# A graph layer on one core: the list of sources in the block kept in one byte, and one broadcast for two chunks

## The chip, the core and the metric

The kernel runs on one core of a Trainium2 chip. A core has TensorE (matmuls; the profile shows its weight loads apart, as PEld), VectorE (DVE), ScalarE (ACT), GpSimd (POOL) and SyncE (SP, which here only issues DMA transfers), and 16 DMA engines that all queues share. The metric is the device time of one execution in microseconds, as the median over runs.

## The reference

One layer of a graph network with attention, then a residual and a layer norm. `N` is 12500 nodes, `D` 128, the attention's width `A` 64, and there are 412500 edges, each with a source and a destination.

```python
q = (X @ Wq)[src]
k = (X @ Wk)[dst]
e = jnp.tanh(q + k)
scores = e @ Wphi
scores = scores - jnp.max(scores)
exp_scores = jnp.exp(scores)
denom = jax.ops.segment_sum(exp_scores, src, num_segments=N)
alpha = exp_scores / (denom[src] + 1e-09)
vy = (X @ Wy_w + Wy_b)[dst]
ve = e @ We
out = jax.ops.segment_sum(alpha[:, None] * (vy + ve), src, num_segments=N)
result = layernorm(x + out)
```

## The kernel before

The kernel has three parts. The first sorts the edges by the block of 128 nodes in which their source lies, and leaves a list of tiles of 128 edges each, so that all edges of a tile have their source in one block. The second, the main part, walks over the tiles. The third divides, adds the residual and normalizes.

At the end of the first part the list holds, for each edge, its destination's row in a table (keys and features, 192 numbers a row) and the number of its source within its block, 0 to 127. That last number is kept in two forms: `lo` (`src_in_block`), one column a tile, with the edges along the partitions; and `lolist` (`src_in_block_list`), in device memory, one row of 128 numbers a tile. `scalar_lists` converts the numbers (L1168, into `lows_b`), and `sync_lists` stores them (L1113, L1115).

The main part goes in steps of 4 tiles (`QUAD`); 4 steps are a chunk of 16 tiles (`CHUNK`). Some 822 steps run here. A step q passes through the engines so, each engine working at another step at the same moment, in an order that is written out by hand in `tensor_steps`, `scalar_steps` and `vector_steps`:

- GpSimd gathers the destinations' rows with 4 indirect DMAs (L1283) into a ring of 9 slots (`RING`). It waits for `totalled` of the step that had the slot before. Each 16th step, beginning with step 8, is left out: its rows were gathered during the sort (`ahead(q)`), and SP loads them (L1265).
- SP broadcasts the chunk's row of `lolist` to all 128 partitions (L1259, into `lob`, two buffers). It waits until VectorE has used the buffer.
- VectorE compares that broadcast row with the number of each partition (L1353, `turned_onehots`), which makes the transposed one-hots `ohT` of a whole chunk. This is done once a chunk, in the second step of the chunk before, behind the step's scores.
- TensorE picks each edge's query with a matmul of `ohT` (L1306) and raises `queried`.
- VectorE adds the three bf16 parts of the query (L1369) and the gathered key (L1373), ScalarE takes the tanh (L1328), VectorE the scores (L1382, L1384), and ScalarE makes weighted one-hots (L1332, L1338, L1346).
- TensorE sums the tile's edges into its block with a float32 matmul (L1317) and raises `totalled`; VectorE adds that to the block's running sums (L1406) and raises `accumulated`, for which the matmul of two steps later waits.

In a step s, VectorE does L1369 and L1373 of step s - 1, L1382 and L1384 of step s - 2, L1353 if s is the second of its chunk, and L1406 of step s - 4. TensorE does L1306 of step s and L1317 of step s - 3.

SP's program for the main part is `sync_steps`. For a chunk that begins with a step of rows gathered ahead, the broadcast is split in two, since the tiles of that step stand elsewhere in the list; the load of the rows follows one chunk later:

```python
e.wait_ge(onehots_T_made, c - LOB + 1)
for q0, n in [(q, 1), (q + 1, QUADS_PER_CHUNK - 1)] if ahead(q) else [(q, QUADS_PER_CHUNK)]:
    ...
b = q - QUADS_PER_CHUNK
if b >= 0 and ahead(b):
    if b >= RING:
        e.wait_ge(totalled, b - RING + 1)
    e.dma_start(slot[:, b % RING, :, 0:ROW], ...)
```

Of the kernel before, what the change touches and what calls it, by code (L numbers as in the profile page):

```python
# [4 lines left out]
PARTS = 128  # L5
COLS = 64
UNIT = 16
QUAD = 4
UNITS_PER_ROW = COLS // UNIT
CHUNK = 16  # L10
SORT_CHUNK = 28
QUADS_PER_CHUNK = CHUNK // QUAD
# [21 lines left out]
def gnn_program(nc, x, src, dst, Wq, Wk, Wphi, Wy_w, Wy_b, We, out):  # L34
    f32, i32, u32 = mybir.dt.float32, mybir.dt.int32, mybir.dt.uint32
    bf16, f16 = mybir.dt.bfloat16, mybir.dt.float16
    ALU, ACT, AX = mybir.AluOpType, mybir.ActivationFunctionType, mybir.AxisListType
# [9 lines left out]
    ROW = A + D  # L47
# [10 lines left out]
    NTS = -(-max_tiles // CHUNK) * CHUNK  # L58
# [15 lines left out]
    AHEAD_EVERY, AHEAD_AT = 16, 8  # L74
# [16 lines left out]
    ahead_rows = nc.dram_tensor("rows_gathered_ahead", (AHEAD_STEPS, PARTS, QUAD * ROW), f32).ap()  # L91
    lolist = nc.dram_tensor("src_in_block_list", (NTS, PARTS), bf16).ap()
# [3 lines left out]
    def sb(where, name, shape, dt):  # L96
        return where.enter_context(nc.sbuf_tensor(name, shape, dt))
# [4 lines left out]
    with ctx:  # L102
# [951 lines left out]
        sums = sb(main, "block_sums", [PARTS, NB * SUMS], f32)  # L1054
        lists = ExitStack()
        gidx = sb(lists, "dst_rows", [PARTS, NTS], i32)
        lo = sb(lists, "src_in_block", [PARTS, NTS], f32)
        RING, LOB = 9, 2
        FIRST = 5
        SCORES = 3  # L1060
        STEP_ROWS = QUAD * PARTS
        score = sb(lists, "scores", [PARTS, SCORES, CHUNK], f32)
        cmax = sb(lists, "chunk_max", [PARTS, NTS // CHUNK], f32)
        slot = sb(lists, "gathered", [PARTS, RING, QUAD, SLOT], f32)
        off = sb(lists, "src_distances", [PARTS, 2, QUAD, PARTS], bf16)
        lob = sb(lists, "src_in_block_rows", [PARTS, LOB, CHUNK * PARTS], bf16)
        ohT = sb(lists, "src_onehots_T", [PARTS, 2, CHUNK * PARTS], bf16)
# [3 lines left out]
        part0 = sb(lists, "partition_number_from_0", [PARTS, 1], f32)  # L1071
        rows_sb = sums[:, 0:-(-NTS // PARTS) * PARTS]
        lows_i = sums[:, -(-NTS // PARTS) * PARTS:2 * -(-NTS // PARTS) * PARTS].bitcast(i32)
        lows_b = sums[:, 2 * -(-NTS // PARTS) * PARTS:3 * -(-NTS // PARTS) * PARTS].bitcast(bf16)
# [15 lines left out]
        def ahead(q):  # L1090

            return q % AHEAD_EVERY == AHEAD_AT and q // AHEAD_EVERY < AHEAD_STEPS
# [126 lines left out]
        def lows_upto(c):  # L1219

            return sum(32 if ahead(k * QUADS_PER_CHUNK) else 16 for k in range(c % LOB, c + 1, LOB))

        assert AHEAD_EVERY % QUADS_PER_CHUNK == 0 and AHEAD_AT % QUADS_PER_CHUNK == 0
# [28 lines left out]
        def sync_steps(e, first, end, limit):  # L1252
            for q in range(-(-first // QUADS_PER_CHUNK) * QUADS_PER_CHUNK, min(end, limit), QUADS_PER_CHUNK):
                c = q // QUADS_PER_CHUNK
                if c >= LOB:
                    e.wait_ge(onehots_T_made, c - LOB + 1)
                for q0, n in [(q, 1), (q + 1, QUADS_PER_CHUNK - 1)] if ahead(q) else [(q, QUADS_PER_CHUNK)]:
                    o, t = (q0 - q) * STEP_ROWS, tile_of(q0)
                    e.dma_start(lob[:, c % LOB, o:o + n * STEP_ROWS], lolist[t:t + n * QUAD, :].rearrange("(a t) e -> a (t e)", a=1)  # L1259
                                .to_broadcast([PARTS, n * STEP_ROWS])).then_inc(lows_loaded[c % LOB], 16)  # L1260
                b = q - QUADS_PER_CHUNK
                if b >= 0 and ahead(b):
                    if b >= RING:
                        e.wait_ge(totalled, b - RING + 1)
                    e.dma_start(slot[:, b % RING, :, 0:ROW], ahead_rows[b // AHEAD_EVERY].rearrange("p (j d) -> p j d", d=ROW)).then_inc(ahead_loaded, 16)  # L1265
# [83 lines left out]
        def turned_onehots(e, c):  # L1349
            e.wait_ge(lows_loaded[c % LOB], lows_upto(c))  # L1350
            if c >= 2:
                e.wait_ge(queried, (c - 1) * QUADS_PER_CHUNK)
            e.tensor_scalar(ohT[:, c % 2, :], lob[:, c % LOB, :], part0[:, :], None, ALU.is_equal).then_inc(onehots_T_made, 1)  # L1353
# [365 lines left out]
```

## Time and profile before

| | us |
|---|---|
| median of 3 runs | 5853.03 |
| lowest and highest | 5849.66, 5854.53 |
| the profiled execution, its time | 5801.71 |
| the profiled execution, its span | 5799.9 |
| VectorE busy in the span | 4190.1 (72%) |
| GpSimd busy in the span | 3774.3 (65%) |
| ScalarE busy in the span | 3652.4 (63%) |
| TensorE busy in the span | 3439.2 (59%) |

The times of the profile's rows are of one execution, the profiled one. The span goes from the first to the last instruction; 1.8 us lie around it. A busy time is the sum of an engine's instructions; an idle time in a row of a group is what the engine stood still just before the instructions of that group, and behind the arrow stands what ended it. "Remote" means that the semaphore rose and the trace names nobody for it; "issue" that no wait of the profile ended there.

### The profile page before, as it was taken

To read this page: it belongs to the slowest core of one execution; us is meant where nothing else is said; L and a number is where in the kernel's file an instruction comes from. 1 tells how busy PE (TensorE), PEld (TensorE's weight loads), DVE (VectorE), ACT (ScalarE), POOL (GpSimd) and SP (SyncE) were. 2 spreads that over 40 slices of the span, in tenths; PEclk is the share of its full clock that TensorE was granted. 3 is DMA by queue.
4 is the path that set the end of the run, shared out by engine and by line. 5 is a ranking of instruction groups with operands and counts; after the bars stand their busy time and mean duration, and the time that the engine had idled before them with its cause. 6 is when DMAs were issued, how large, how long until landed. Compare 5 with 4: busy or idle time off the path is not lost. (4 is left out here: it accounts for less than half of the span.)

```text
span 5799.9 us, 83839 instructions
## 1 busy us (share of the span) xinstructions
PE 3439.2 (59%) x19333; PEld 2721.6 (47%) x19333; DVE 4190.1 (72%) x9868; ACT 3652.4 (63%) x14079; POOL 3774.3 (65%) x3677
## 2 busy tenths in 40 slices
PE   7799989835555555455555555555555555555456
PEld 6566656524444444444444444444444444444346
DVE  6799999856666666666667666666666667666667
ACT  3799999845555555555555565555555565555555
POOL 1148888876666666666666666666666666666664
PEclk9899999867677777776777677777777677777768
DMA  2202111143333333333333333333333333333333
GB/s 85 69 10 54 50 54 53 57 116 99 95 97 99 96 97 99 95 97 100 95 97 99 96 97 99 96 96 100 95 97 99 96 97 99 96 97 99 91 90 104
DMA packets 347786, 515.47 MB, mean 89 GB/s; under 512 B 122620, under 2 KB 261150, under 8 KB 347038
## 3 DMA queue, kind: packets, MB, share of 16 engines
q0 software_dynamic: 165888, 325.74, 21.6%
q1 hardware_dynamic: 175486, 182.29, 10.1%
q8 instruction: 175, 2.87, 0.2%
q14 instruction: 317, 2.60, 0.1%
q10 hardware_dynamic: 5920, 1.97, 0.1%
HBM read 474.88 MB, written 40.00 MB: 89 GB/s over the span
## 5 line engine op out<-in xcount | busy, mean ns | idle before, releaser
L1283 POOL DMA_INDIRECT gathered<-table,dst_rows x3076 | 2967.3, 965 | 1494.5 <-issue 834.2
L1317 PE MATMUL bank<-gathered,weighted_onehots 128*128 128x193 f32 x6576 | 1869.9, 447 | 1931.5 <-DVE block_sums L1406 1640.4
L1317 PEld LDWEIGHTS bank<-gathered,weighted_onehots 128*128 128x128 f32 x6576 | 1552.7, 264 | 2130.4 <-issue 1939.5
L1406 DVE TENSOR_TENSOR block_sums<-block_sums,bank 128x193 f32 x3288 | 1165.6, 354 | 1138.3 <-remote 614.5
L1328 ACT ACTIVATE gathered<-gathered 128x256 f32<-128x256 f32 x822 | 345.5, 420 | 1534.8 <-DVE gathered L1373 1163.1
L1338 ACT ACTIVATE weighted_onehots<-src_distances,score_less_shift 128x128 f32<-128x128 bf16 x3288 | 1049.7, 390 | 42.5 <-ACT score_less_shift L1332 14.0
L1346 ACT ACTIVATE src_distances<-row_to,src_in_block 128x128 bf16<-128x128 f32 x3288 | 1037.0, 386 | 0.0
L1369 DVE TENSOR_REDUCE gathered<-bank 128x128 f32<-128x384 f32 x1644 | 834.3, 550 | 232.4 <-remote 203.6
L985 ACT ACTIVATE places_past_far<-bank,stat 128x98 bf16<-128x98 f32 x2727 | 889.5, 984 | 23.7 <-issue 13.2
L985 ACT ACTIVATION_READ_ACCUMULATOR places_past_far<-bank,stat 128x1 f32 x2727 | 869.6, 847 | 0.0
L1306 PE MATMUL bank<-q_parts,src_onehots_T 128*128 x3288 | 599.4, 311 | 220.7 <-DVE gathered L1373 172.0
L1306 PEld LDWEIGHTS bank<-q_parts,src_onehots_T 128*128 128x128 bf16 x3288 | 401.9, 123 | 430.7 <-issue 386.8
L1033 POOL DMA_INDIRECT sorted_list<-sorted_groups,unit_destinations x248 | 383.9, 1548 | 246.6 <-DVE sorted_groups L949 171.2
L1332 ACT ACTIVATE score_less_shift<-scores,stat 128x4 f32<-128x4 f32 x822 | 244.4, 297 | 308.0 <-issue 199.8
L1010 PE MATMUL bank<-block_onehots,before_far 128*128 128x392 bf16 x806 | 411.9, 511 | 0.0
L1017 PE MATMUL bank<-col_records,row_onehots 128*128 128x128 f16 x3223 | 402.6, 298 | 6.3 <-DVE col_records L922 6.3
L1017 PEld LDWEIGHTS bank<-col_records,row_onehots 128*128 128x128 bf16 x3223 | 375.4, 117 | 48.1 <-issue 29.0
L1373 DVE TENSOR_TENSOR gathered<-gathered 128x256 f32<-128x256 f32 x822 | 350.2, 426 | 28.2
L1384 DVE TENSOR_REDUCE scores<-e_times_phi 128x4 f32<-128x256 f32 x822 | 345.2, 420 | 28.0
L1046 POOL DMA_INDIRECT rows_ahead<-table,dst_rows_ahead x192 | 319.0, 1661 | 58.5 <-issue 57.3
L1009 PE MATMUL bank<-base_parts_flat,ones_in_rows_and 128*128 128x392 bf16 x806 | 297.4, 369 | 92.5 <-DVE places L932 51.7
L1382 DVE TENSOR_TENSOR e_times_phi<-gathered,phi 128x256 f32<-128x256 f32 x822 | 344.9, 420 | 1.0
(240 smaller groups left out, 2535.2 us busy)
## 6 DMA issues: line engine op xcount, KB each, us to landing
src_in_block_rows<-src_in_block_list SPq DMA_DIRECT2D x158, 512.0 KB
gathered<-table,dst_rows POOLq DMA_INDIRECT x3076
rows_gathered_ahead<-rows_ahead SPq DMA_DIRECT2D x48, 384.0 KB
src_in_block_rows<-src_in_block_list SPq DMA_DIRECT2D x48, 384.0 KB
gathered<-rows_gathered_ahead SPq DMA_DIRECT2D x48, 384.0 KB
table<-in_x SPq DMA_DIRECT2D x4, 1562.5 KB
x_in<-in_x SPq DMA_DIRECT2D x24, 256.0 KB, 3.0
src_in_block_rows<-src_in_block_list SPq DMA_DIRECT2D x48, 128.0 KB
```

The source lines that it names most:

```text
L985: made = e.activation(past_far[:, k % 3, j, :], PL[b % len(PL)][:, j * NB:(j + 1) * NB], ACT.Relu, bias=NEAR, accum_out=pos[:, g % 2, t0 + ...
L1010: e.matmul(o, before_far[:, :], hot[:, g % 2, c, h0 // PB, :, 0:mt].rearrange("p b t -> p t b"), start=False, stop=True).then_inc(placed, 1)
L1017: made = e.matmul(O[:, 0:2 * COLS], hotr[:, k, t // PB, :, t % PB], recc[:, k, :, t // PB, :, t % PB], start=c + t == 0, stop=c * SORT_CHU ...
L1033: e.indirect_dma_start(slist, bass.IndirectOffsetOnAxis(ap=dest[:, o:o + 1].bitcast(u32), axis=0), sortd[:, g, j * UNIT:(j + 1) * UNIT], N ...
L1283: e.indirect_dma_start(slot[:, r, j, 0:ROW], None, table, bass.IndirectOffsetOnAxis(ap=rows.bitcast(u32), axis=0)).then_inc(gathered[r], 16)
L1306: made = e.matmul(QK[q % 2][j // 2][:, j % 2 * 3 * A:(j % 2 + 1) * 3 * A], ohT[:, c % 2, o:o + PARTS], q3[:, bass.ds(b, 3 * A)], start=Tru ...
L1317: made = e.matmul(SM[q % 2 * 2 + j // 2][:, o:o + SUMS], ohw[:, q % 3, j, :], slot[:, r, j, A:SLOT], start=True, stop=True)
L1338: made = e.activation(ohw[:, q % 3, j, :], off[:, q % 2, j, :], ACT.Exp, bias=shifted[:, q % 3, j:j + 1], scale=-APART)
L1346: made = e.activation(off[:, q % 2, j, :], row1[:, :], ACT.Abs, bias=lo[:, t:t + 1], scale=-1.0)
L1369: made = e.tensor_reduce(slot[:, r, 2 * h:2 * h + 2, ROW:ROW + A], QK[q % 2][h][:, 0:6 * A].rearrange("p (j s f) -> p j f s", s=3, f=A), A ...
L1373: e.tensor_tensor(slot[:, r, :, ROW:ROW + A], slot[:, r, :, ROW:ROW + A], slot[:, r, :, 0:A], ALU.add).then_inc(added_qk, 1)
L1406: e.tensor_tensor(sums[:, bass.ds(b, SUMS)], sums[:, bass.ds(b, SUMS)], SM[q % 2 * 2 + j // 2][:, o:o + SUMS], ALU.add).then_inc(accumulat ...
```

## The change

The list `lolist` has one byte a number in place of bf16, and so have the SBUF tiles `lows_b` and `lob`. A buffer of `lob` holds two chunks (a pair, `PAIR`), so it has the same 4096 bytes a partition as before. `sync_steps` goes by pairs: one broadcast covers 8 steps, or two cover them where the pair begins with a step of rows gathered ahead (1 step and 7 steps). A pair's buffer is refilled when both chunks of the pair that had it have been compared. The load of the rows gathered ahead stands right behind the broadcast of its own pair. `turned_onehots` still makes the one-hots of one chunk, from its half of the pair, with bytes as source and bf16 as result.

```diff
-    lolist = nc.dram_tensor("src_in_block_list", (NTS, PARTS), bf16).ap()
+    lolist = nc.dram_tensor("src_in_block_list", (NTS, PARTS), u8).ap()
...
-        lob = sb(lists, "src_in_block_rows", [PARTS, LOB, CHUNK * PARTS], bf16)
+        lob = sb(lists, "src_in_block_rows", [PARTS, LOB, PAIR * CHUNK * PARTS], u8)
...
-        lows_b = sums[:, 2 * -(-NTS // PARTS) * PARTS:3 * -(-NTS // PARTS) * PARTS].bitcast(bf16)
+        lows_b = sums[:, 2 * -(-NTS // PARTS) * PARTS:3 * -(-NTS // PARTS) * PARTS].bitcast(u8)
...
-        def lows_upto(c):
-
-            return sum(32 if ahead(k * QUADS_PER_CHUNK) else 16 for k in range(c % LOB, c + 1, LOB))
...
+        PAIR_STEPS = PAIR * QUADS_PER_CHUNK
+
+        def pair_pieces(pair):
+
+            q = pair * PAIR_STEPS
+            n = min(PAIR_STEPS, NTS // QUAD - q)
+            return [(q, 1), (q + 1, n - 1)] if ahead(q) else [(q, n)]
+
+        def lows_upto(pair):
+
+            return sum(16 * len(pair_pieces(k)) for k in range(pair % LOB, pair + 1, LOB))
...
         def sync_steps(e, first, end, limit):
-            for q in range(-(-first // QUADS_PER_CHUNK) * QUADS_PER_CHUNK, min(end, limit), QUADS_PER_CHUNK):
-                c = q // QUADS_PER_CHUNK
-                if c >= LOB:
-                    e.wait_ge(onehots_T_made, c - LOB + 1)
-                for q0, n in [(q, 1), (q + 1, QUADS_PER_CHUNK - 1)] if ahead(q) else [(q, QUADS_PER_CHUNK)]:
+            for q in range(-(-first // PAIR_STEPS) * PAIR_STEPS, min(end, limit), PAIR_STEPS):
+                pair = q // PAIR_STEPS
+                if pair >= LOB:
+                    e.wait_ge(onehots_T_made, (pair - LOB + 1) * PAIR)
+                for q0, n in pair_pieces(pair):
                     o, t = (q0 - q) * STEP_ROWS, tile_of(q0)
...
-                b = q - QUADS_PER_CHUNK
-                if b >= 0 and ahead(b):
-                    if b >= RING:
-                        e.wait_ge(totalled, b - RING + 1)
-                    e.dma_start(slot[:, b % RING, :, 0:ROW], ahead_rows[b // AHEAD_EVERY].rearrange("p (j d) -> p j d", d=ROW)).then_inc(ahead_loaded, 16)
+                if ahead(q):
+                    if q >= RING:
+                        e.wait_ge(totalled, q - RING + 1)
+                    e.dma_start(slot[:, q % RING, :, 0:ROW], ahead_rows[q // AHEAD_EVERY].rearrange("p (j d) -> p j d", d=ROW)).then_inc(ahead_loaded, 16)
...
         def turned_onehots(e, c):
-            e.wait_ge(lows_loaded[c % LOB], lows_upto(c))
+            pair, o = c // PAIR, c % PAIR * CHUNK * PARTS
+            e.wait_ge(lows_loaded[pair % LOB], lows_upto(pair))
             if c >= 2:
                 e.wait_ge(queried, (c - 1) * QUADS_PER_CHUNK)
-            e.tensor_scalar(ohT[:, c % 2, :], lob[:, c % LOB, :], part0[:, :], None, ALU.is_equal).then_inc(onehots_T_made, 1)
+            e.tensor_scalar(ohT[:, c % 2, :], lob[:, pair % LOB, o:o + CHUNK * PARTS], part0[:, :], None, ALU.is_equal).then_inc(onehots_T_made, 1)
```

## Rows read from the trace of the kernel before

**Rows 1.** Step loop: length, busy us of PE, PEld, DVE, ACT, POOL; clock, DMA share

```profile
1218.00:5698.00 4480.00, 2347.94 (x9835) 1940.25 (x9836) 3049.87 (x7780) 2599.80 (x8196) 2969.33 (x3079) 0.73 0.35 97
```

**Rows 2.** Groups by line, step loop: count | busy us, mean ns | idle before, releasers

```profile
L1283 POOL DMA_INDIRECT gathered<-table,dst_rows x3076 | 2967.3, 965 | 1494.5 <-issue 834.2 <-remote 575.4 <-PE bank L1317 84.9
L1317 PE MATMUL bank<-gathered,weighted_onehots 128*128 128x193 f32 x6547 | 1862.0, 447 | 1923.6 <-DVE block_sums L1406 1632.6 <-issue 233.2 <-ACT weighted_onehots L1338 52.7
L1406 DVE TENSOR_TENSOR block_sums<-block_sums,bank 128x193 f32 x3268 | 1158.5, 354 | 1134.9 <-remote 614.5 <-issue 121.1 <-PE bank L1317 75.5
L1369 DVE TENSOR_REDUCE gathered<-bank 128x128 f32<-128x384 f32 x1642 | 833.3, 550 | 229.7 <-remote 203.6 <-issue 23.1 <-PE bank L1306 3.0
...
L1353 DVE TENSOR_SCALAR src_onehots_T<-src_in_block_rows,partition_number_from 128x2048 bf16<-128x2048 bf16 x206 | 160.4, 778 | 0.0
```

**Rows 3.** Waits of SP in the step loop: us in total, times, longest

```profile
SPq L1259 <- DVE src_onehots_T L1353: 2160.1, 115, 28.4
SPq L1265 <- remote: 425.7, 39, 14.8
```

**Rows 4.** DMA queue of SP and issues of the broadcasts, whole span

```profile
q1 hardware_dynamic: 175486, 182.29, 10.1%
...
src_in_block_rows<-src_in_block_list SPq DMA_DIRECT2D x158, 512.0 KB
...
src_in_block_rows<-src_in_block_list SPq DMA_DIRECT2D x48, 384.0 KB
...
src_in_block_rows<-src_in_block_list SPq DMA_DIRECT2D x48, 128.0 KB
```

**Rows 5.** Timeline, end of the first part: start us, length us, instruction

```profile
1207.09 3.07 ACT L1168 ACTIVATE block_sums<-block_sums 128x3456 bf16<-128x3456 int32 x1
...
1209.70 0.95 POOL L1283 DMA_INDIRECT gathered<-table,dst_rows_of_the_opening  x1 [0.30 <-issue]
...
1210.56 1.64 DVE L1146 TENSOR_SCALAR dst_rows<-gathered 128x2832 int32<-128x2832 int32 x1
1210.95 3.30 POOL L1283 DMA_INDIRECT gathered<-table,dst_rows_of_the_opening  x1 [0.31 <-issue]
...
1212.23 1.90 DVE L1148 TENSOR_SCALAR gathered<-gathered 128x3344 int32<-128x3344 int32 x1
```

**Rows 6.** Timeline, opening of the main part

```profile
1219.49 7.06 DVE L1357 MEMSET block_sums<- 128x8406 f32 x1 [3.23 <-issue]
...
1226.48 0.91 DVE L1353 TENSOR_SCALAR src_onehots_T<-src_in_block_rows,partition_number_from 128x2048 bf16<-128x2048 bf16 x1
```

**Rows 7.** Groups by line, VectorE in the first part

```profile
L885 DVE TENSOR_TENSOR rows_ahead<-rows_ahead 128x3136 bf16<-128x3136 f32 x2 | 6.8, 3418 | 0.0
...
L280 DVE CAST edge_block_low<-base_parts 128x3223 bf16<-128x3223 int32 x1 | 1.8, 1844 | 0.0
...
L1138 DVE CAST block_sums<-block_sums 128x1792 f32<-128x1792 int32 x1 | 1.1, 1093 | 0.0
```

**Rows 8.** Timeline of VectorE at two places of the step loop

```profile
3005.82 0.76 DVE L1353 TENSOR_SCALAR src_onehots_T<-src_in_block_rows,partition_number_from 128x2048 bf16<-128x2048 bf16 x1
3008.23 1.82 DVE L1406 TENSOR_TENSOR block_sums<-block_sums,bank 128x193 f32 x4 [1.66 <-PE bank L1317]
...
3029.76 0.75 DVE L1353 TENSOR_SCALAR src_onehots_T<-src_in_block_rows,partition_number_from 128x2048 bf16<-128x2048 bf16 x1
3030.43 1.81 DVE L1406 TENSOR_TENSOR block_sums<-block_sums,bank 128x193 f32 x4
...
3042.27 0.84 DVE L1406 TENSOR_TENSOR block_sums<-block_sums,bank 128x193 f32 x2 [3.94 <-remote]
```

**Rows 9.** Waits of VectorE in the step loop: us in total, times, longest

```profile
DVE block_sums L1406 <- remote: 614.5, 178, 5.6
...
DVE gathered L1369 <- remote: 203.6, 58, 7.2
...
DVE block_sums L1406 <- PE bank L1317: 75.5, 75, 2.2
```

More of the change, by code:

```diff
@@ L35, in gnn_program @@
     f32, i32, u32 = mybir.dt.float32, mybir.dt.int32, mybir.dt.uint32
-    bf16, f16 = mybir.dt.bfloat16, mybir.dt.float16
+    bf16, f16, u8 = mybir.dt.bfloat16, mybir.dt.float16, mybir.dt.uint8
     ALU, ACT, AX = mybir.AluOpType, mybir.ActivationFunctionType, mybir.AxisListType
@@ L1057, in gnn_program @@
         lo = sb(lists, "src_in_block", [PARTS, NTS], f32)
-        RING, LOB = 9, 2
+        RING, LOB, PAIR = 9, 2, 2
         FIRST = 5
@@ L1217, in wait_for_rows @@
                 e.wait_ge(gathered[q % RING], landed_upto(q))
-        def lows_upto(c):
-            return sum(32 if ahead(k * QUADS_PER_CHUNK) else 16 for k in range(c % LOB, c + 1, LOB))
-        assert AHEAD_EVERY % QUADS_PER_CHUNK == 0 and AHEAD_AT % QUADS_PER_CHUNK == 0
+        PAIR_STEPS = PAIR * QUADS_PER_CHUNK
[5 more added lines that the diff above has]
+            return sum(16 * len(pair_pieces(k)) for k in range(pair % LOB, pair + 1, LOB))
+        assert AHEAD_EVERY % PAIR_STEPS == 0 and AHEAD_AT % PAIR_STEPS == 0
         def block_registers(e, name):
@@ L1252, in sync_steps @@
         def sync_steps(e, first, end, limit):
-            for q in range(-(-first // QUADS_PER_CHUNK) * QUADS_PER_CHUNK, min(end, limit), QUADS_PER_CHUNK):
-                c = q // QUADS_PER_CHUNK
-                if c >= LOB:
-                    e.wait_ge(onehots_T_made, c - LOB + 1)
-                for q0, n in [(q, 1), (q + 1, QUADS_PER_CHUNK - 1)] if ahead(q) else [(q, QUADS_PER_CHUNK)]:
-                    o, t = (q0 - q) * STEP_ROWS, tile_of(q0)
-                    e.dma_start(lob[:, c % LOB, o:o + n * STEP_ROWS], lolist[t:t + n * QUAD, :].rearrange("(a t) e -> a (t e)", a=1)
-                                .to_broadcast([PARTS, n * STEP_ROWS])).then_inc(lows_loaded[c % LOB], 16)
-                b = q - QUADS_PER_CHUNK
-                if b >= 0 and ahead(b):
-                    if b >= RING:
-                        e.wait_ge(totalled, b - RING + 1)
-                    e.dma_start(slot[:, b % RING, :, 0:ROW], ahead_rows[b // AHEAD_EVERY].rearrange("p (j d) -> p j d", d=ROW)).then_inc(ahead_loaded, 16)
+            for q in range(-(-first // PAIR_STEPS) * PAIR_STEPS, min(end, limit), PAIR_STEPS):
[3 more added lines that the diff above has]
+                for q0, n in pair_pieces(pair):
+                    o, t = (q0 - q) * STEP_ROWS, tile_of(q0)
+                    e.dma_start(lob[:, pair % LOB, o:o + n * STEP_ROWS], lolist[t:t + n * QUAD, :].rearrange("(a t) e -> a (t e)", a=1)
+                                .to_broadcast([PARTS, n * STEP_ROWS])).then_inc(lows_loaded[pair % LOB], 16)
+                if ahead(q):
+                    if q >= RING:
+                        e.wait_ge(totalled, q - RING + 1)
+                    e.dma_start(slot[:, q % RING, :, 0:ROW], ahead_rows[q // AHEAD_EVERY].rearrange("p (j d) -> p j d", d=ROW)).then_inc(ahead_loaded, 16)
         def gpsimd_steps(e, first, end, limit):
```

## The prediction, made before the changed kernel was run

> **What bounds the kernel now.** I read the stretches first [rows 1]. The step loop runs from about 1218 to 5698 us, 4480 of the 5799.9 us of the span, so the change lies in three quarters of the time. No engine is full in it: VectorE is busy 3049.87 us (68%), GpSimd 2969.33 us (66%), ScalarE 58%, TensorE 52%, and the DMA engines 35%. A stage in which nothing is full is set by waits between engines, so the groups of instructions by line come next [rows 2]. VectorE's two waiting places are L1406 (adds a step's sums, waits for TensorE's `totalled`) with 1134.9 us of idle time ahead of it, and L1369 (adds the query parts) with 229.7 us. TensorE's matmul of L1317 in turn stands idle 1923.6 us, of which 1632.6 us ended with VectorE's L1406. So VectorE and TensorE hand the work to and fro, and VectorE is the one that is waited for longer. A microsecond more on VectorE is therefore not free by itself; it is free where VectorE would have stood waiting anyway.
>
> How much VectorE waits for others: at L1406 614.5 ("remote") + 75.5 (TensorE by name), and 203.6 us "remote" at L1369, together 894 us [rows 2]. L1406 waits for no semaphore that a DMA raises, only for TensorE's, so its "remote" stands for TensorE with the link lost. Over 206 chunks of 16 tiles a chunk takes 4480 / 206 = 21.7 us and holds 894 / 206 = 4.3 us of such waiting, the other 17.4 us being VectorE's own work and its gaps. GpSimd's gathers (L1283) stood waiting for a free slot 575.4 + 84.9 = 660 us, so GpSimd is ahead of the loop and does not set it.
>
> The queue that carries the broadcasts is SP [rows 3]: L1259 waits 2160.1 us for the one-hots of L1353, that is, for its buffer to come free. SP is early everywhere, and no row has L1353 idle ahead of it: its idle time is 0.0 over 206 [rows 2].
>
> **The change part by part.**
>
> *Broadcasts and SP.* Before, 158 + 48 + 48 = 254 transfers, 206 chunks of 512 KB, 105 MB in all [rows 4]. After, 822 steps are 103 pairs of chunks (8 steps each) of 128 rows x 4096 B, again 512 KB: 53 MB, with 48 pairs split in two, so 151 issues. Removed: 103 issues and 53 MB. By bytes, the broadcasts are 105/182 of queue q1 and so of its 10.1% share, about 6% of the engines' time; half of that, 3%, goes. I cost this at nothing: the DMA engines are 35% busy in the loop [rows 1], L1353 never waits for a broadcast, and SP waits 2160 us. If the cover were gone (a broadcast coming late), L1353 would show idle time; a pair is asked for once the one-hots of the chunk three ahead of it are made, some 65 us before its use, where it was two chunks before.
>
> *The ahead rows.* The load of L1265 now stands right behind its own pair's broadcast, one SP turn earlier. It waits for `totalled` in both kernels, and SP already waits there 425.7 us [rows 3], so it is issued at the same moment; behind it on SP only the next broadcast is queued, which is used more than ten steps later. Nothing.
>
> *The list's making.* Once: ScalarE's L1168 writes bytes in place of two-byte numbers (3.07 us [rows 5]), and L1113 stores half the bytes in as many pieces. VectorE's L1357 clear (7.06 us) follows, and the first L1353 comes behind that [rows 6], so the first broadcast, of the same 512 KB, stays covered. For the store I take nothing, bound of some 3 us either way by the length of L1168.
>
> *The one-hots, L1353.* Its source is now one byte, its result still bf16. Before, 778 ns for 2048 elements, 206 times, 160.4 us [rows 2]. No row has a byte source. Bounds: below, it keeps 778 ns and costs nothing more. Two elements a cycle: a cast of 1792 four-byte elements took 1093 ns [rows 7] and a tensor_scalar of 3344 took 1.90 us [rows 5], so 0.52 ns an element and 1093 + 256 x 0.52 = 1226 ns at 2048; the cast from int32 to bf16 (3223 elements, 1844 ns [rows 7]) lies on the same line although source and result differ in width. Above, one a cycle: the 3136 elements of L885 took 3418 ns [rows 7], 1.09 ns each, so 2232 ns at 2048. I take the line of the mixed cast, which is nearest in kind: a single source in SBUF, types of unequal width, bf16 out; with the 28 ns by which L1353's mean now stands over its usual 0.75 us [rows 8], 1250 ns. Added: 472 ns x 206 = 97 us of VectorE; at one a cycle (2232 - 778) x 206 = 300 us; at the low end 0.
>
> The row shows 0.38 ns an element for the all-bf16 form and 0.52 and more wherever a type is wider. The Trainium skill's "VectorE: DVE Perf Modes", section "What auto-detection actually checks", says that the fastest mode wants every tensor 16 bits wide, and that a single SBUF source of another width falls to two a cycle; this is the rule that speaks against the change. By its breakdown for 2048 elements an estimate is 1.22 us, which would make the sum 92 us in place of 97; no row here shows a byte.
>
> *What of the 97 us reaches the end.* L1353 stands in one step of four, ahead of that step's L1406. Two places in the trace show both cases [rows 8]. At 3005.82 L1353 is followed by 1.66 us of waiting for TensorE: 0.47 us more would vanish in it. At 3029.76 L1406 follows at once (3030.43), and the next wait, 3.94 us, comes three steps later at 3042.27; the TensorE work that it waits for is itself released by an L1406 in between, so that work would come 0.47 us later too, and the delay passes on. TensorE's work of a step is released by VectorE's L1406 one or two steps before; a wait in L1353's own step or the next absorbs the delay, a wait in the other two steps does not. Waits on TensorE are 178 + 75 + 58 = 311, 1.5 a chunk [rows 9]. With two of four steps able to absorb, I pass on half: 97 / 2 = 49 us.
>
> *GpSimd beside it.* At 1210.95 a gather's descriptor work took 3.30 us in place of 0.95 while two VectorE tensor_scalars of 1.64 and 1.90 us ran [rows 5]: that kind holds up GpSimd. L1353 longer by 0.47 us may hold it up 97 us more in all. It has 660 us of slot waits in which that disappears; I cost it at nothing, 97 us if that cover is gone. The Trainium skill's "SBUF — State Buffer", section "Who interferes with whom", calls this an exclusive lock for the whole instruction; the 3.30 us agrees.
>
> **The sum** against the profiled execution: 5801.71 + 49 = 5851 us, +0.84%. That execution lies 0.9% under the median of the runs, 5853.03; the same share on the median gives 5902, say 5900.
>
> **The rivals.**
> 1. *Hidden whole.* VectorE waits 4.3 us a chunk, nine times the 0.47 us added. If every chunk's waits soak it up: 5853. For it: the size of the waiting. Against: waits come 1.5 a chunk, and half lie where they only move.
> 2. *All passes on.* If the waits are of fixed length from the moment VectorE releases TensorE, nothing is absorbed: 5853 + 97 = 5950; for it, 1632.6 us of TensorE waiting on L1406.
> 3. *One element a cycle.* 300 us more, half to all passed on: 6003 to 6153. Against it: every single-source row of unequal width ran at two a cycle.
> 4. *Faster: the broadcasts were what came in the way.* Place: the 203.6 us "remote" at L1369, which waits also for gathered rows, and rows share the DMA engines with the broadcasts. If these waits are late rows and go with the broadcast bytes, half of 203.6, 102 us, is won, and 49 are lost: 5853 - 53 = 5800. It decides once the win is over 49 us, that is, when at least half of those waits are rows held up by broadcasts. Against it: GpSimd is ahead by its slot waits, and the larger "remote" of L1406 cannot be a DMA at all.
>
> **How the numbers follow.** Likeliest (chance 0.46): half passed on, 5900; its own range, a quarter to three quarters, 5877 to 5926. Hidden whole 0.15; all passed on 0.12; one a cycle 0.08; faster by the broadcasts 0.19. About 0.2%, 12 us, is what can be told from no change. Faster: 0.19 and a little of chance, 0.21. Same: 0.15. Slower: 0.64. For eight in ten the range reaches to the faster case and to the all-passed case and into the one-a-cycle case at half: 5795 to 6010.
>
> **What would show it.** L1353 as bf16<-uint8 at 1.2 to 1.3 us, 206 times, about 257 us; near 0.78 us or 2.2 us my price is wrong. L1259 with 151 issues, and q1 some 53 MB lighter. The waits ahead of L1406 and L1369 smaller by about 50 us in all, and the loop longer by the other 49; if the waits fall by far more, the broadcasts mattered, and if they grow, the longer L1353 made a new wait. L1283's mean up by at most 97 us / 3076 = 31 ns, its slot waits down by as much. L1353 with idle time ahead of it would mean that pairs come late. The prediction is wrong in sign if the loop gets shorter while L1353 gets longer.

## The result, and the profile after

| | median us | lowest to highest | runs |
|---|---|---|---|
| before | 5853.03 | 5849.66 to 5861.03 | 9 |
| after | 5862.57 | 5860.76 to 5875.64 | 9 |

The ratio is 1.002, 95% interval 1.0012 to 1.0029: slower by 9.5 us, in the direction forecast, where the forecast had 49. The profiled execution of after took 5861.78 us (span 5860.0). Beside the 5801.71 of before's profiled execution that looks like 60 us, but chips differ: in the experiments below the unchanged kernel took 5842 to 5862 us on three chips and 5797 to 5821 us on two others, and 5801.71 fits the second kind (the record does not name its chip). So I compare rows also with another profiled execution of the unchanged kernel, `before_again` below, with a span of 5840.7 us.

The lines of after are seven to eight further down: L1290 are the gathers (L1283 before), L1324 the float32 matmul (L1317), L1361 the compare (L1353), L1377 the query parts (L1369), L1414 the block sums (L1406), L1267 the broadcast (L1259), L1272 the load of the rows gathered ahead (L1265). First the step loop of after as one stretch (columns as in [rows 1]), then its groups by line in that stretch, which answer to [rows 2].

```profile
1218.00:5758.00 4540.00, 2352.69 (x9834) 1939.21 (x9835) 3156.55 (x7780) 2598.04 (x8196) 3080.61 (x3079) 0.72 0.31 84
```

```profile
L1290 POOL DMA_INDIRECT gathered<-table,dst_rows x3076 | 3078.0, 1001 | 1442.7 <-issue 852.0 <-remote 469.2 <-PE bank L1324 121.6
L1324 PE MATMUL bank<-gathered,weighted_onehots 128*128 128x193 f32 x6546 | 1864.4, 448 | 1907.7 <-DVE block_sums L1414 1604.4 <-issue 202.8 <-ACT weighted_onehots L1345 75.4
...
L1414 DVE TENSOR_TENSOR block_sums<-block_sums,bank 128x193 f32 x3268 | 1159.5, 355 | 999.3 <-remote 485.0 <-issue 114.0 <-PE bank L1324 75.9
...
L1377 DVE TENSOR_REDUCE gathered<-bank 128x128 f32<-128x384 f32 x1642 | 833.8, 550 | 320.2 <-remote 247.0 <-issue 72.4 <-PE bank L1313 0.7
...
L1361 DVE TENSOR_SCALAR src_onehots_T<-src_in_block_rows,partition_number_from 128x2048 bf16<-128x2048 uint8 x206 | 270.1, 1311 | 0.0
```

The compare takes 1311 ns, 270.1 us in all, 109.7 more than in [rows 2]. The gathers have become slower by 36 ns each, 110.7 us in all. Both engines do what they were feared to do, and the end moves by a tenth of either. Nobody waits for a broadcast: idle 0.0 ahead of L1361.

Now the same groups of the unchanged kernel, from `before_again`:

```profile
L1283 POOL DMA_INDIRECT gathered<-table,dst_rows x3075 | 2975.4, 968 | 1528.9 <-issue 835.9 <-remote 626.4 <-PE bank L1317 66.6
...
L1406 DVE TENSOR_TENSOR block_sums<-block_sums,bank 128x193 f32 x3288 | 1167.3, 355 | 1221.6 <-remote 729.6 <-issue 92.6 <-PE bank L1317 74.1
...
L1369 DVE TENSOR_REDUCE gathered<-bank 128x128 f32<-128x384 f32 x1644 | 834.8, 550 | 195.2 <-remote 169.4 <-issue 24.0 <-PE bank L1306 1.7
```

VectorE's waits for others at the two places ("remote" and TensorE by name) are 729.6 + 74.1 + 169.4 + 1.7 = 975 us there and 485.0 + 75.9 + 247.0 + 0.7 = 809 us after: 166 us less waiting. By the same four numbers the execution of [rows 2] has 897 us, so two executions of one kernel differ by 78 us, and the fall is 88 to 166 us. As far as such rows can tell, that is where the compare's 110 us went.

The SP queue's waits in the loop of after, and its DMA queue with the broadcasts (answering to [rows 3] and [rows 4]):

```profile
SPq L1272 <- PE bank L1324: 916.2, 18, 53.8
SPq L1267 <- DVE src_onehots_T L1361: 705.2, 20, 49.1
SPq L1272 <- remote: 622.5, 11, 60.8
```

```profile
q1 hardware_dynamic: 160654, 127.86, 7.1%
...
src_in_block_rows<-src_in_block_list SPq DMA_DIRECT2D x55, 512.0 KB
...
src_in_block_rows<-src_in_block_list SPq DMA_DIRECT2D x48, 448.0 KB
...
src_in_block_rows<-src_in_block_list SPq DMA_DIRECT2D x48, 64.0 KB
```

151 issues and 54.4 MB less on q1. SP's waiting has moved from the broadcast to the load behind it, which is now asked for earlier.

### The profile page after: what moved, and what is told of

Same layout as the page of the kernel before. It is cut to its first block and busy times, and to the rows that moved or that the text cites. A ratio compares the mean times of both kernels' runs of the same rounds, so it can differ in the third digit from the quotient of the medians.

```text
span 5860.0 us, 83736 instructions
## 1 busy us (share of the span) xinstructions
PE 3446.4 (59%) x19333; PEld 2724.4 (46%) x19333; DVE 4297.5 (73%) x9868; ACT 3652.6 (62%) x14079; POOL 3883.4 (66%) x3677
## 5 line engine op out<-in xcount | busy, mean ns | idle before, releaser
L1290 POOL DMA_INDIRECT gathered<-table,dst_rows x3076 | 3078.0, 1001 | 1442.7 <-issue 852.0
L1324 PE MATMUL bank<-gathered,weighted_onehots 128*128 128x193 f32 x6576 | 1873.6, 448 | 1914.3 <-DVE block_sums L1414 1610.9
L1324 PEld LDWEIGHTS bank<-gathered,weighted_onehots 128*128 128x128 f32 x6576 | 1554.5, 264 | 2117.8 <-issue 1878.5
L1414 DVE TENSOR_TENSOR block_sums<-block_sums,bank 128x193 f32 x3288 | 1166.6, 355 | 1002.8 <-remote 485.0
L1377 DVE TENSOR_REDUCE gathered<-bank 128x128 f32<-128x384 f32 x1644 | 834.8, 550 | 322.9 <-remote 247.0
L1353 ACT ACTIVATE src_distances<-row_to,src_in_block 128x128 bf16<-128x128 f32 x3288 | 1037.1, 386 | 0.0
L985 ACT ACTIVATE places_past_far<-bank,stat 128x98 bf16<-128x98 f32 x2727 | 889.5, 1002 | 23.2 <-issue 11.7
```

Of the source, the lines that this page charges most:

```text
L985: made = e.activation(past_far[:, k % 3, j, :], PL[b % len(PL)][:, j * NB:(j + 1) * NB], ACT.Relu, bias=NEAR, accum_out=pos[:, g % 2, t0 + ...
L1290: e.indirect_dma_start(slot[:, r, j, 0:ROW], None, table, bass.IndirectOffsetOnAxis(ap=rows.bitcast(u32), axis=0)).then_inc(gathered[r], 16)
L1324: made = e.matmul(SM[q % 2 * 2 + j // 2][:, o:o + SUMS], ohw[:, q % 3, j, :], slot[:, r, j, A:SLOT], start=True, stop=True)
L1353: made = e.activation(off[:, q % 2, j, :], row1[:, :], ACT.Abs, bias=lo[:, t:t + 1], scale=-1.0)
L1377: made = e.tensor_reduce(slot[:, r, 2 * h:2 * h + 2, ROW:ROW + A], QK[q % 2][h][:, 0:6 * A].rearrange("p (j s f) -> p j f s", s=3, f=A), A ...
L1414: e.tensor_tensor(sums[:, bass.ds(b, SUMS)], sums[:, bass.ds(b, SUMS)], SM[q % 2 * 2 + j // 2][:, o:o + SUMS], ALU.add).then_inc(accumulat ...
```

## The experiments

Each kernel ran alternately with the kernel before on one chip. In the other kernels too the line numbers shift by what the kernel adds; the names of the tiles stay. Chips differ: the kernel before took about 5847 us on three of the chips and about 5805 on two, so only ratios are compared across chips.

| kernel | us | before beside it | ratio, 95% interval |
|---|---|---|---|
| before_again | 5846.51 | 5847.22 | 0.9996 (0.9987 to 1.0005) |
| fast_compare | 5848.40 | 5847.22 | 1.0001 (0.9992 to 1.0010) |
| slow_compare | 5849.22 | 5847.22 | 1.0004 (0.9995 to 1.0013) |
| bytes_by_chunk | 5859.22 | 5847.22 | 1.0021 (1.0012 to 1.0030) |
| byte_halves | 5852.41 | 5846.09 | 1.0008 (0.9999 to 1.0017) |
| pool_more | 5856.60 | 5846.09 | 1.0021 (1.0012 to 1.0030) |
| slow_reduce | 5853.90 | 5846.09 | 1.0013 (1.0004 to 1.0022) |
| pe_more | 5856.03 | 5846.09 | 1.0013 (1.0004 to 1.0022) |
| after_again | 5809.71 | 5806.27 | 1.0010 (1.0001 to 1.0019) |
| byte_halves_again | 5805.44 | 5806.27 | 1.0006 (0.9997 to 1.0015) |
| pool_more_4 | 5817.47 | 5806.27 | 1.0023 (1.0014 to 1.0032) |
| three_gathers | 4951.35 | 5806.27 | 0.8528 (0.8516 to 0.8540) |
| after_three_gathers | 5061.40 | 5848.43 | 0.8654 (0.8639 to 0.8668) |
| three_and_memsets | 4971.58 | 5848.43 | 0.8503 (0.8489 to 0.8517) |
| half_rows | 5848.80 | 5848.43 | 1.0003 (0.9993 to 1.0013) |
| fourth_by_sp | 4956.48 | 5848.43 | 0.8472 (0.8458 to 0.8487) |
| three_gathers_again | 4948.28 | 5804.91 | 0.8529 (0.8515 to 0.8543) |
| after_three_gathers_again | 5057.28 | 5804.91 | 0.8710 (0.8697 to 0.8723) |

### The change taken apart: before_again, fast_compare, bytes_by_chunk, slow_compare

`before_again` is the kernel before, unchanged.

> The kernel before, unchanged, to see how far a second profile and a second set of times lie from the first (profiled execution 5801.71 us, median of the runs 5853.03 us). If the profiled execution of before was a chance draw from a spread, the new one lies elsewhere, nearer 5853 us, and the 60 us between the two profiles overstate the change. If a profiled execution of this program is always 50 us faster, it comes out near 5802 us again. Times: 5853 us within 12 us by either.

Its profiled execution took 5842.55 us, near the times beside it.

`fast_compare` is after with everything but the slow compare: the pair's 4096 bytes are read as 2048 bf16.

```diff
-            e.tensor_scalar(ohT[:, c % 2, :], lob[:, pair % LOB, o:o + CHUNK * PARTS], part0[:, :], ...
+            e.tensor_scalar(ohT[:, c % 2, :], lob[:, pair % LOB, :].bitcast(bf16), part0[:, :], ...
```

> All of the change (bytes in the list, pairs, half of the broadcast traffic) but the slower compare: the one-hots' instruction reads the pair's 4096 bytes as 2048 bf16 numbers, so its source is 16 bits wide again. The numbers compared are wrong ones (and the list's numbers are a quarter), so queries are left out of the scores; all instructions and transfers stay. Theory A (the traffic is free, and most of the slower compare is hidden in VectorE's waits): 5853 us within 12. Theory B (the slower compare costs about the 49 us predicted, and the halved broadcasts give 40 of them back): 5813 us, 40 less than before. The compare should take 0.75 us by either.

`bytes_by_chunk` is before with bytes in `lolist`, `lob` and `lows_b`, still one broadcast a chunk.

```diff
-        lob = sb(lists, "src_in_block_rows", [PARTS, LOB, CHUNK * PARTS], bf16)
+        lob = sb(lists, "src_in_block_rows", [PARTS, LOB, CHUNK * PARTS], u8)
```

> The byte list alone: one broadcast a chunk as before, of half the bytes, no pairs. Theory A: as the changed kernel, 5862 us within 12. Theory B: as the changed kernel too if the bytes are what is won, but 5880 us or more if it is the smaller number of broadcasts (206 bursts stay). So it tells bytes from bursts within B, and a time below 5850 us would speak against pairs.

`slow_compare` is before with VectorE's time alone added: one more compare a chunk, into a spare tile.

```diff
+            e.tensor_scalar(spare[:, :], lob[:, c % LOB, 0:1536], part0[:, :], None, ALU.is_equal)
             e.tensor_scalar(ohT[:, c % 2, :], lob[:, c % LOB, :], part0[:, :], ...
```

> The kernel before with a second, smaller compare (1536 bf16 numbers into a spare tile) ahead of each of the 206, some 0.53 us more of VectorE a chunk, 110 us in all, as much as the byte source adds; the traffic stays at two bytes. Theory A: within 12 us of the changed kernel, 5853 to 5875 us. Theory B: 49 us over before, about 5902 us, range 5885 to 5930.

The rows, groups by line in the loop: of `fast_compare`, of `bytes_by_chunk`, and of `slow_compare`.

```profile
L1414 DVE TENSOR_TENSOR block_sums<-block_sums,bank 128x193 f32 x3268 | 1160.0, 355 | 1258.2 <-remote 782.1 <-issue 113.9 <-PE bank L1324 38.0
...
L1377 DVE TENSOR_REDUCE gathered<-bank 128x128 f32<-128x384 f32 x1642 | 833.6, 550 | 155.7 <-remote 123.6 <-issue 28.1 <-PE bank L1313 4.0
...
L1361 DVE TENSOR_SCALAR src_onehots_T<-src_in_block_rows,partition_number_from 128x2048 bf16<-128x2048 bf16 x206 | 157.4, 764 | 0.0
```

```profile
L1283 POOL DMA_INDIRECT gathered<-table,dst_rows x3076 | 3081.0, 1002 | 1434.0 <-issue 855.9 <-remote 472.4 <-PE bank L1317 105.7
...
L1353 DVE TENSOR_SCALAR src_onehots_T<-src_in_block_rows,partition_number_from 128x2048 bf16<-128x2048 uint8 x206 | 268.9, 1305 | 0.0
```

```profile
L1285 POOL DMA_INDIRECT gathered<-table,dst_rows x3076 | 2962.3, 963 | 1543.3 <-issue 829.0 <-remote 617.7 <-PE bank L1319 96.6
...
L1355 DVE TENSOR_SCALAR spare<-src_in_block_rows,partition_number_from 128x1536 bf16<-128x1536 bf16 x206 | 130.6, 634 | 0.5 <-issue 0.5
```

Half the broadcast bytes, pairs and SP's new order are worth nothing (1.0001), and L1414 still waits 782.1 us "remote" without them. The whole 0.2% is the byte compare's (1.0021 with it alone). But it does not look like VectorE's time alone: 131 us more of that in `slow_compare` gave 1.0004, though the two intervals just touch. What `bytes_by_chunk` has and `slow_compare` lacks is the slower gather, 1002 ns against 963.

### Doses: slow_reduce, pe_more, pool_more, byte_halves

`slow_reduce` is before with some 350 us of VectorE more, in a reduce:

```diff
+            e.tensor_reduce(spare[:, :], lob[:, c % LOB, 0:1536], AX.X, ALU.max)
```

> The kernel before with a maximum over 1536 numbers of the broadcast row ahead of each compare, by an instruction that takes one element a cycle, about 1.7 us a chunk and 350 us in all, three times the byte's cost, on VectorE alone. It shows where the cover ends. Theory A/C (VectorE stands waiting some 900 us and the loop's time is set elsewhere): less than 40 us over before, 5850 to 5887 us. Theory D (VectorE is the bound or nearly so): 200 us or more, over 6050 us.

`pe_more` adds a matmul a step into columns that nobody reads:

```diff
+                        if j == 1:
+                            e.matmul(QK[q % 2][0][:, 6 * A:6 * A + 128], ohT[:, c % 2, o:o + PARTS], q3[:, 0:128], start=True, stop=True)
```

> The kernel before with one more matmul a step (128 columns of bf16, into columns of the query bank that nobody reads), some 0.1 us at the upper clock with its weight load and 0.2 us at the lower, so 80 to 160 us more of TensorE in all. If the loop's time is set by TensorE, whose semaphores VectorE finds late, the time rises by that much: 5930 to 6010 us. If TensorE has room (its records fill 52% of the loop), within 12 us of before.

`pool_more` adds a GpSimd memset once a chunk, behind the slot wait (two buffers, ordered by a semaphore):

```diff
+                if q % QUADS_PER_CHUNK == 1 and q > RING:
...
+                    e.memset(spare[:, k % 2, :], 0.0).then_inc(spare_set, 1)
```

> The kernel before with a small GpSimd memset (128 x 192 f32 into a spare tile) once a chunk between the gathers, some 0.3 to 0.6 us, so 60 to 120 us more of GpSimd; nothing else changed. Theory C: GpSimd's work reaches the end by a tenth or so, as in the changed kernel: 8 to 15 us over before, 5855 to 5862 us. Theory D: GpSimd waits some 690 us for slots, so nothing: 5847 us within 6.

`byte_halves` is after with the byte compare in two instructions of 1024:

```diff
+            e.tensor_scalar(ohT[:, c % 2, 0:HALF], lob[:, pair % LOB, o:o + HALF], ...
+            e.tensor_scalar(ohT[:, c % 2, HALF:], lob[:, pair % LOB, o + HALF:o + 2 * HALF], ...
```

> The changed kernel with the byte compare in two instructions of 1024 bytes each, 0.75 us apiece, so that VectorE is as busy or a little busier but GpSimd is never held up longer at a stretch than before. Theory C (the 0.2% comes from the one long compare that holds up the gathers' issue, mean 965 to 1001 ns): the mean falls back to about 970 ns and the time to 5847 us, as before. Theory D (VectorE's time is what shows, the last tenth of it): VectorE is some 15 to 20 us busier still, so 5860 us or more.

The groups by line of `slow_reduce`, and the added matmul of `pe_more`:

```profile
L1409 DVE TENSOR_TENSOR block_sums<-block_sums,bank 128x193 f32 x3276 | 1162.0, 355 | 964.4 <-remote 382.8 <-PE bank L1319 142.2 <-issue 112.1
...
L1355 DVE TENSOR_REDUCE spare<-src_in_block_rows 128x1 f32<-128x1536 bf16 x206 | 359.5, 1745 | 0.5 <-issue 0.5
```

```profile
L1306 PE MATMUL bank<-q_parts,src_onehots_T 128*128 128x128 bf16 x822 | 220.9, 269 | 0.0
```

359.5 us on VectorE cost 7.8 us at the end, 2%; the waits ahead of L1409 gave way. `pe_more` gave TensorE 220.9 us more and cost 9.9 us, so TensorE has room as well. No engine's dose reached the end in proportion. `pool_more` suggested for a moment that GpSimd's time is what counts (54 us there, 10.5 at the end), and `byte_halves` (gathers at 967 ns again) that the hold on GpSimd is the remaining 0.2%. Both were put to a second test.

### The second test of GpSimd's time: after_again, byte_halves_again, pool_more_4, three_gathers

The first two are kernels already told, side by side.

> The kernel after, unchanged, as the yardstick for the kernel with the compare in two halves beside it. Hold theory (the 0.2% comes from one long byte compare that holds up GpSimd's gathers): ratio 1.0020 (1.0012 to 1.0029), mean of a gather about 1001 ns. Rival, that the 0.2% is only VectorE's 110 us more: the same ratio here; the next kernel tells them apart.

> After, with the byte compare in two instructions of 1024 elements (769 + 743 ns in the earlier run, so VectorE has about 41 us more than in after, while the gathers took 967 ns, not 1001). Hold theory: faster than after, by about 7 us or more than half of the 0.2%, gather mean 967 ns. Rival, VectorE's own time: not faster than after, rather a few us slower, ratio 1.0020 or more.

`pool_more_4` has the memset in every step that gathers.

> Before, with one 128x192 f32 memset on GpSimd in every step that gathers (it was one a chunk, 54 us in all, and cost 0.21%), behind the step's slot wait. Theory that GpSimd's own time reaches the end in part: some 770 memsets, 206 us of GpSimd, four times the cost, about +0.8% (5895). Rival, that the loop has no place for GpSimd's time and the earlier 0.21% was something else, such as the one step in four that was out of order: +0.2% or less, the slot waits smaller by the memsets' time.

`three_gathers`:

```diff
-                for j in range(QUAD):
+                for j in range(QUAD if q < 2 * RING else QUAD - 1):
                     t = tile_of(q) + j
```

> Before, with the fourth gather of a step left out from step 18 on, so that the fourth tile of such a step keeps older rows and the sums are of these: GpSimd has 760 gathers fewer, about 735 us less, and the DMA engines a quarter fewer rows. Theory that GpSimd's time reaches the end in part (a tenth to a fifth): 75 to 150 us faster, 5700 to 5775. Rival, that VectorE, ScalarE and TensorE set the step among themselves through their waits and gathers are only hidden work: within 0.2% of before, slot waits larger by the 735 us.

Groups by line, of `byte_halves_again` and of `pool_more_4`:

```profile
L1290 POOL DMA_INDIRECT gathered<-table,dst_rows x3074 | 2980.5, 970 | 1483.2 <-issue 850.4 <-remote 488.3 <-PE bank L1324 144.5
...
L1362 DVE TENSOR_SCALAR src_onehots_T<-src_in_block_rows,partition_number_from 128x1024 bf16<-128x1024 uint8 x206 | 158.7, 771 | 0.5 <-issue 0.5
L1363 DVE TENSOR_SCALAR src_onehots_T<-src_in_block_rows,partition_number_from 128x1024 bf16<-128x1024 uint8 x206 | 153.1, 743 | 0.0
```

```profile
L1290 POOL DMA_INDIRECT gathered<-table,dst_rows x3076 | 3023.0, 983 | 827.7 <-issue 772.5 <-POOL spare L1286 22.6 <-PE bank L1324 2.6
...
L1286 POOL MEMSET spare<- 128x192 f32 x765 | 208.1, 272 | 421.6 <-remote 361.2 <-PE bank L1324 60.3
```

Four times the memsets cost the same 0.2% as one, out of slot waits that shrank to 361.2 + 60.3 + 2.6 = 424 us. So GpSimd's time does not reach the end in proportion either. The kernel after cost only 0.10% this time (3.4 us), half of the 0.20% expected. The halved compare came out 4.3 us below it, as the hold theory wants, but the intervals overlap: not settled.

`three_gathers` is the finding. Leaving out 757 gathers made the kernel 855 us faster, far more than was forecast by either theory. They are about 730 us of GpSimd's busy time, or 946 us at the 1.25 us from the start of one gather to the start of the next. The gathers set the loop's pace after all; whether through GpSimd's time is the next question.

### What about the gathers, and does the compare count without them

`after_three_gathers` is after with the same edit; it ran twice, the second time beside `three_gathers_again`.

> The kernel after, with the fourth gather of a step left out from step 18 on, as in three_gathers (4951.35 us), so that the fourth tile keeps older rows. Theory that the gathers set the pace of the loop at four a step and leave VectorE slack of some 1 us a step, in which the slower compare disappears: here VectorE has no slack (40 us of waits on TensorE in three_gathers), so the compare's 110 us pass on, 80 to 110 us more than three_gathers: 5030 to 5060, ratio 0.866 to 0.872. Rival, that a longer compare is absorbed in any case since it only moves work between VectorE's waits and its gaps: 4951 to 4965, ratio 0.853 to 0.855.

> Before with the fourth gather of a step left out from step 18 on, again, as the yardstick for the kernel beside it: ratio to before 0.847 to 0.854.

> After with the fourth gather left out, on the same chip as the yardstick. If all of the compare's extra 0.53 us a chunk passes on where VectorE has no slack: 105 to 115 us over three_gathers_again. If only what lies in half of the steps does, as the prediction had it: about 55 us. If it is absorbed: under 15 us.

`three_and_memsets`:

```diff
+                if q >= 2 * RING:
+                    for h in range(2):
...
+                        e.memset(spare[:, h, :], 0.0).then_inc(spare_set, 1)
                 for j in range(QUAD if q < 2 * RING else QUAD - 1):
```

> three_gathers, with two 128x440 f32 memsets a step on GpSimd in place of the gather left out: GpSimd gets back about 1 us a step, but no transfer. If GpSimd's own time is what makes four gathers slow, back by most of the 855 us, above 5600; if it is the transfer of the fourth gather or its being a gather, within 1% of three_gathers, 4950 to 5000.

`half_rows`:

```diff
-                    e.indirect_dma_start(slot[:, r, j, 0:ROW], None, table,
+                    e.indirect_dma_start(slot[:, r, j, 0:w], None, table if w == ROW else table.rearrange("n (h d) -> (n h) d", h=2),
```

> Before, with every gather from step 18 on reading the first half of a row's length (384 B in place of 768 B, from a table seen as half rows, so the numbers are other ones and the second half of a slot keeps older numbers): the same number of gathers, half their bytes. If bytes set the pace: at least as fast as three_gathers, below 5000. If it is the number of gathers, or of their rows: within 0.5% of before.

`fourth_by_sp`, in `sync_steps`, with VectorE's wait for the rows extended by `fourth_loaded`:

```diff
+                if q >= 2 * RING and not ahead(q):
+                    e.wait_ge(totalled, q - RING + 1)
...
+                    e.dma_start(slot[:, q % RING, QUAD - 1, 0:ROW], table[t:t + PARTS, :]).then_inc(fourth_loaded, 16)
```

> Before, with the fourth gather of a step from step 18 on replaced by a transfer that SP issues: 128 neighbouring rows of the table (not the edges' rows) into the same place of the slot, so that as many bytes land in as many rows, but GpSimd makes three lists a step. If the bytes or the landing of the rows set the pace, within 1% of before; if it is GpSimd's making of the gathers, near three_gathers, 4950 to 5050.

Groups by line, of `three_gathers_again` and then of `after_three_gathers_again`:

```profile
L1283 POOL DMA_INDIRECT gathered<-table,dst_rows x2319 | 2238.8, 965 | 1364.9 <-issue 619.3 <-PE bank L1317 615.9 <-remote 129.7
...
L1406 DVE TENSOR_TENSOR block_sums<-block_sums,bank 128x193 f32 x3256 | 1152.2, 354 | 527.2 <-issue 162.0 <-PE bank L1317 33.7 <-remote 8.6
...
L1369 DVE TENSOR_REDUCE gathered<-bank 128x128 f32<-128x384 f32 x1634 | 828.6, 549 | 6.5 <-PE bank L1306 5.0 <-remote 1.5
...
L1353 DVE TENSOR_SCALAR src_onehots_T<-src_in_block_rows,partition_number_from 128x2048 bf16<-128x2048 bf16 x205 | 156.5, 763 | 0.0
```

```profile
L1290 POOL DMA_INDIRECT gathered<-table,dst_rows x2319 | 2299.0, 991 | 1411.9 <-PE bank L1324 723.2 <-issue 596.6 <-remote 92.1
...
L1414 DVE TENSOR_TENSOR block_sums<-block_sums,bank 128x193 f32 x3248 | 1149.4, 354 | 520.6 <-issue 154.0 <-PE bank L1324 44.4 <-remote 1.6
...
L1361 DVE TENSOR_SCALAR src_onehots_T<-src_in_block_rows,partition_number_from 128x2048 bf16<-128x2048 uint8 x205 | 265.4, 1295 | 0.0
```

With three gathers a step, VectorE's waits for others are 33.7 + 8.6 + 5.0 + 1.5 = 49 us in the whole loop, against 975 in `before_again`. And there the byte compare costs 5057.28 - 4948.28 = 109.0 us: all of its 265.4 - 156.5 = 108.9, within the spread of either kernel's five runs (16 and 18 us). The same edit that is worth 0.2% under four gathers is worth 2.2% under three. (The first `after_three_gathers`, on another chip than its yardstick, came out 110 us over it by time and 74 by ratio, and could not tell all from two thirds.)

Rows of the three others: `three_and_memsets` (two), `fourth_by_sp`, `half_rows`.

```profile
L1414 DVE TENSOR_TENSOR block_sums<-block_sums,bank 128x193 f32 x3236 | 1146.7, 354 | 524.6 <-issue 171.5 <-PE bank L1325 27.6 <-remote 5.1
...
L1287 POOL MEMSET spare<- 128x440 f32 x1506 | 671.1, 484 | 62.1 <-PE bank L1325 43.5 <-issue 17.8
```

```profile
L1417 DVE TENSOR_TENSOR block_sums<-block_sums,bank 128x193 f32 x3244 | 1150.1, 355 | 525.5 <-issue 177.5 <-PE bank L1328 19.0 <-remote 7.6
```

```profile
L1407 DVE TENSOR_TENSOR block_sums<-block_sums,bank 128x193 f32 x3280 | 1164.2, 355 | 1198.2 <-remote 711.3 <-issue 116.2 <-PE bank L1318 45.6
```

GpSimd given 671 us of memsets in place of the gathers: still fast (0.8503), "remote" 5.1. The bytes given back by SP, into the same place: still fast (0.8472), "remote" 7.6. All four gathers with half the bytes: not faster (1.0003), "remote" 711.3. So it is neither bytes nor rows landing in the slots, and GpSimd's time is at most a part of it. The memsets gave back less than the gathers took, but an estimate bounds that part: four gathers a step and the gaps between them fill 2975.4 + 835.9 = 3811 us in `before_again`, and a loop of three gathers is some 3610 us long, so GpSimd's time alone could explain about 200 of the 855 us. What is left is the fourth gather as something that GpSimd makes and that its own queue carries (`fourth_by_sp` changes who issues it, the queue and the rows read, all at once).

The trace of the kernel before narrows it down. Around the last wait of [rows 8], the 3.94 us until 3042.27, stand:

```profile
3036.29 1.54 PE L1317 MATMUL bank<-gathered,weighted_onehots 128*128 128x193 f32 x8 [1.78 <-DVE block_sums L1406]
...
3038.66 0.95 POOL L1283 DMA_INDIRECT gathered<-table,dst_rows  x1 [0.30 <-issue]
3039.91 0.95 POOL L1283 DMA_INDIRECT gathered<-table,dst_rows  x1 [0.30 <-issue]
3042.32 0.94 POOL L1283 DMA_INDIRECT gathered<-table,dst_rows  x1 [1.46 <-remote]
```

By its record, the matmul that VectorE waits for ended at 3037.83. GpSimd went on with gathers until 3040.86 and then stood still. VectorE and GpSimd both wait here for TensorE's `totalled`, and they go on within 0.05 us of each other, 4.4 us after the matmul. Most of the loop looks like this. VectorE has 237 such "remote" waits in that trace, all of them for semaphores that TensorE raises. The last matmul on record that raises the semaphore had ended 4.5 us earlier (median), and 194 of the waits (82%) end while GpSimd pauses between gathers for longer than the usual 0.30 us, though such pauses fill only 12% of the loop. So TensorE's signals seem to reach the others late while gathers follow one another closely. Whether the matmul or only its signal is late (the ends of matmuls are modelled), and what in a gather does it, no run shows: the mechanism stays open.

## Why the prediction was right and wrong

*Right.* The broadcasts, SP's order, the rows gathered ahead and the list's making cost and gave nothing (`fast_compare`). The compare's price: 1250 ns and 97 us forecast, 1311 ns and 109.7 us measured, on the two-elements-a-cycle line that was chosen. The Trainium skill's page "VectorE: DVE Perf Modes", section "What auto-detection actually checks", has a single SBUF source that is not 16 bits wide fall to two elements a cycle; the 1311 ns agree with that, against the 1.22 us estimated from its breakdown. Rival 3 (one element a cycle) and rival 4 (faster by the broadcasts) fell; with the broadcast bytes halved, L1377 of `fast_compare` still waits 123.6 us "remote" and no time is won.

*The step that failed: "What of the 97 us reaches the end".* It passed on half, 49 us. The chip passed on 9.5 of 110, and 2.0 of 131 and 7.8 of 359 in the doses. The argument was that a delay in two of four steps only moves TensorE's next release, and so the next wait. Its example, the wait until 3042.27, was misread: by the record TensorE's matmul had ended 4.4 us before, so the end of that wait did not hang on when VectorE had released it. The argument holds when VectorE and TensorE set the pace between them. They don't here: with one gather fewer a step, VectorE runs the same 822 steps 855 us sooner, 1.04 us a step, and there the byte compare's 109 us pass on whole. So under four gathers it has about 4.2 us of slack a chunk, which is the 4.3 us of waiting that the prediction had counted and then discounted. Against that, 0.53 us is absorbed nearly whole: rival 1, with 5853 and a chance of 0.15, was the nearest case.

*The premise under it*, in the first part: "GpSimd is ahead of the loop and does not set it", read from 660 us of slot waits. GpSimd's time is indeed nearly free up to them (`pool_more_4`), yet its fourth gather sets the pace. Nor do the waits show that it is ahead of the work: 248 of them end "remote" in the trace of before, 4.0 us (median) after the last recorded matmul that raises `totalled` had ended. The 1632.6 us that TensorE waits on VectorE's L1406 [rows 2] looked like a handshake of two engines; in `three_gathers` the loop goes 855 us faster with the same instructions on both. (TensorE's mean granted clock in the loop is higher there, 0.79 against 0.73, but `pe_more` shows how little 220.9 us of TensorE's time count.)

*GpSimd beside it.* Forecast: at most 31 ns more a gather and nothing at the end; measured 36 ns, 110.7 us in all, as much as the compare grew, and at most 0.2% at the end. That the 0.2% comes from this hold is supported (it is there in after and `bytes_by_chunk`, where a gather takes 1001 and 1002 ns, and not in `slow_compare`, at 963), but not shown: the halved compare and after overlap, and `slow_reduce` costs 0.13% with gathers at 961 ns. So the direction of the forecast came out right, but that does not speak for its half.

*The signs listed.* L1361 as bf16 from bytes, 151 issues and the lighter queue came as written. The waits fell by more than 50 us, by 88 against [rows 2] and 166 against `before_again`; the prediction named that as a sign that the broadcasts mattered. It was a wrong reading: `slow_reduce`, which leaves the broadcasts as they were, has 382.8 + 142.2 us ahead of its L1409 where `before_again` has 729.6 + 74.1. Waits fall when work fills slack.

## What to carry to other kernels

Where two engines wait for each other in turn and neither is full, ask which third thing the step's length follows, and test it by leaving that work out, not by adding to it: 359 us more on VectorE and 208 us more on GpSimd cost 0.13% and 0.23%, and one gather of four left out gave 15%. While a third thing sets the pace, the waiting that an engine shows per step was slack here, and added work under it nearly free; the same work was paid in full once the pace-setter was gone, as the byte compare's 109 us show. Before a wait is put down to the engine whose semaphore ends it, compare when that engine's work ended with when the wait did. A profiled execution can come from another chip than the times beside it (here 0.7% apart), so take its sizes and not its total.

## What the runs showed of the hardware

With four indirect gathers a step, VectorE's waits for TensorE's sums end without a named releaser ("remote") for 729.6 us; with three gathers for 8.6, though TensorE and VectorE run the same instructions. Under four, VectorE and GpSimd go on 4.5 and 4.0 us (medians) after the last recorded matmul that raises their semaphore. Each gather left out gave 855 / 757 = 1.13 us, more than its own 0.97 us on GpSimd and less than the 1.25 us from one gather's start to the next.

One byte compare of 2048 elements takes 1311 ns and raises the mean gather from 965 to 1001 ns; two of 1024 elements take 771 + 743 ns, more in sum, and leave it at 970; two short bf16 compares back to back (634 ns and a usual one) go with 963. The Trainium skill's page "SBUF — State Buffer", section "Who interferes with whom", has VectorE's two-port modes block GpSimd for the whole instruction; that the length of the single instruction matters, more than the sum, is in these rows.
